# The 831 edge tiles of an attention stage, grouped 12, 54 times 15, 9 in place of 6, 55 times 15

**Trace summary.** How to read it: one execution, slowest core, us unless ns; L and a number is a source line. 1 busy time by engine, 2 the same in 40 slices (tenths; PEclk the granted TensorE clock), 3 DMA queues, 4 the chain that set the end, 5 groups by cost and what they waited for, 6 DMA issues and landing times.

```text
span 2096.5 us, 27157 instructions
## 1 busy us (share of the span) xinstructions
PE 1743.1 (83%) x8553; PEld 1452.7 (69%) x8553; DVE 1032.6 (49%) x2649; ACT 478.4 (23%) x927; POOL 1533.6 (73%) x1634
## 2 busy tenths in 40 slices
PE   3799989989989989899487888888787888787886
PEld 2687877878777777777366666666666766576765
DVE  7832222222222222222357676676676676666675
ACT  1122222222222222222112222222222222312222
POOL 6777777777777777777577777777777777777771
PEclk8999999999999999999679888899898889888898
DMA  5566555665565655664445555555554555545551
GB/s 156 146 188 162 164 166 159 169 165 166 163 166 158 164 163 161 164 164 137 110 125 136 144 139 133 139 144 136 144 136 132 144 143 136 145 133 136 144 141 40
DMA packets 299650, 307.04 MB, mean 146 GB/s; under 512 B 190374, under 2 KB 247630, under 8 KB 299503
## 3 DMA queue, kind: packets, MB, share of 16 engines
q0 software_dynamic: 77424, 214.93, 37.4%
q1 hardware_dynamic: 220364, 88.49, 16.2%
q10 hardware_dynamic: 1714, 1.84, 0.4%
HBM read 277.60 MB, written 27.45 MB: 146 GB/s over the span
## 4 chain that ended last, share of the span: by engine, by line
PE 27%; DVE 14%; POOL 4%; issue 4%; ACT 2%; DMA 0%; DVEq 0%; POOLq 0%
PE bank L1489 22%; POOL arena L1388 4%; DVE arena L1545 3%; PE bank L1454 1%; DVE bank L1650 1%; DVE arena L1656 1%; DVE arena L1654 1%; ACT L1505 1%; PE bank L1446 1%; DVE arena L1678 1%; DVE arena L1676 1%; DVE bank L1673 1%; DVE arena L1534 1%; ACT bank L1513 1%; DVE arena L1557 1%
## 5 line engine op out<-in xcount | busy, mean ns | idle before, releaser
L1388 POOL DMA_INDIRECT arena<-xp_dram,srcT x831 | 787.1, 947 | 270.5 <-issue 234.7
L335 POOL DMA_INDIRECT arena<-in_x,arena x782 | 743.1, 950 | 249.1 <-issue 221.2
L1489 PE MATMUL bank<-arena 128*128 128x264 f32 x2622 | 722.2, 428 | 18.8 <-DVE arena L1545 18.8
L571 PE MATMUL bank<-arena 128*128 128x257 f32 x2524 | 634.6, 387 | 23.1 <-DMA arena<-in_x,arena 22.9
L1489 PEld LDWEIGHTS bank<-arena 128*128 128x128 f32 x2622 | 534.7, 213 | 117.2 <-DVE arena L1545 24.2
L571 PEld LDWEIGHTS bank<-arena 128*128 128x128 f32 x2524 | 460.5, 192 | 85.3 <-DMA arena<-in_x,arena 22.7
L736 DVE TENSOR_TENSOR arena<-bank,arena 128x312 f32<-128x312 f32 x196 | 94.6, 483 | 575.1 <-PE bank L571 575.0
L1545 DVE TENSOR_TENSOR arena<-arena,bank 128x1280 f32<-128x1280 f32 (+1 forms) x167 | 244.7, 1465 | 0.0
L1534 DVE TENSOR_TENSOR arena<-bank,relS 128x375 f32<-128x375 f32 x167 | 90.4, 542 | 82.0 <-PE bank L1489 82.0
L514 PE MATMUL bank<-ident,arena 128*128 128x128 f32 x294 | 61.6, 291 | 71.9 <-ACT arena L639 37.4
L506 PEld LDWEIGHTS bank<-v_edge,arena 128*128 128x128 f32 x832 | 109.3, 192 | 5.5
(11 more groups left out here) (177 smaller groups left out, 1532.7 us busy)
## 6 DMA issues: line engine op xcount, KB each, us to landing
arena<-in_edge_attr SPq DMA_DIRECT2D x51, 512.0 KB
arena<-adst_dram SPq DMA_DIRECT2D x887, 1.0 KB
arena<-xp_dram,srcT POOLq DMA_INDIRECT x831, 2.8
arena<-in_x,arena POOLq DMA_INDIRECT x782, 2.9
arena<-seg_dram SPq DMA_DIRECT2D x56, 192.0 KB
xp_dram<-arena SPq DMA_DIRECT2D x49, 132.0 KB
x_bias_dram<-arena SPq DMA_DIRECT2D x49, 128.0 KB
x_beta_dram<-arena SPq DMA_DIRECT2D x49, 128.0 KB
```

The lines of the kernel that those rows point to most:

```text
L335: nc.gpsimd.indirect_dma_start(out=ring[:, r, t % BATCH, 0:D], out_offset=None, in_=x[:, :], in_offset=bass.IndirectOffsetOnAxis(ap=src0[: ...
L571: last = nc.tensor.matmul(SUM[c % 2][:, 0:D + 1], strips[:, t % STRIPS, at:at + P], ring[:, r, t % BATCH, 0:D + 1], start=(t == OPENS0[c]) ...
L1388: nc.gpsimd.indirect_dma_start(out=rows[:, held(t), :], out_offset=None, in_=xp_dram[:, :], in_offset=bass.IndirectOffsetOnAxis(ap=srcT[:, ...
L1489: last = nc.tensor.matmul(SUM[c % 2][:, 0:XROW], strips1[:, t % SPAN_TILES, at:at + P], rows[:, held(t), :], start=(t == OPENS[c]), stop=( ...
```

**Timings so far.**

- time, median of 3: 2102.78 us (2098.43 to 2103.84)
- the profiled execution: time, span: 2098.18 us, 2096.5 us
- busy over the span: PE, VectorE (DVE), GpSimd (POOL): 83%, 49%, 73%
- gathers of the attention stage (L1388): 831, first at 1014.1 us, last at 2053.3 us
- sums of the attention stage (L1489): 2622 matmuls, 722.2 us busy
- chain that ended last, by line: PE L1489 22%, POOL L1388 4%, DVE L1545 3%

**Computes.**

```python
xp = (x @ W).reshape(n, HEADS, C)
...
alpha = a_src[src] + a_dst[dst] + a_edge
alpha = jax.nn.leaky_relu(alpha, NEG_SLOPE)
m = jax.ops.segment_max(alpha, dst, num_segments=n)
...
ea = jnp.exp(alpha - m[dst])
den = jax.ops.segment_sum(ea, dst, num_segments=n)
attn = ea / (den[dst] + 1e-16)
msg = xp[src] * attn[:, :, None]
out = jax.ops.segment_sum(msg, dst, num_segments=n)
h = out.reshape(n, HEADS * C) + bias
y = x + h
```

**Patch.** The remainder of the 831 tiles is split between both ends. Groups before: one of 6, then 55 of 15. Groups after: one of 12, then 54 of 15, then one of 9. Both have 56 groups. Groups in the middle begin 6 tiles later than before; the first and the last group's rows are weighed in pieces of 6 and 6, and of 5 and 4. Everything else in the stage follows from COUNT.

```diff
         HELD = STEP * SLOTS1
-        COUNT = [USED % SPAN_TILES] + [SPAN_TILES] * (USED // SPAN_TILES)
+        LAST = 9
+        COUNT = [(USED - LAST) % SPAN_TILES] + [SPAN_TILES] * ((USED - LAST) // SPAN_TILES) + [LAST]
         SKIPPED = SPAN_TILES - COUNT[0]
```

**Effect.** About level: a run takes 0.34% more time than it did.

The kernel with groups of 12, 54 times 15 and 9 took 2109.38 us (median of 13 runs, 2103.36 to 2115.42); the kernel before took 2101.59 us (median of 13, 2098.18 to 2105.90). The ratio is 1.0034, with a 95% interval from 1.0024 to 1.0045: a small but real loss. The profiled execution of the changed kernel lies a little above its median: 2111.27 us, with a span of 2109.7 us. That of the kernel before, 2098.18 us, is the lowest of its 13. So the two profiles differ by 13.1 us where the medians differ by 7.8 us.

What follows compares the result with a forecast made beforehand. GpSimd's gathers and the loop of fronts, weighing and sums were taken to pace the attention stage almost equally. 7.5 - 5.2 - 0.5 = +1.8 us gave 2104.5 us, 8 times in 10 between 2097.0 and 2111.0.

Steps and rivals of the forecast that it cites:

- The start: Attention stage's third group: begins 6 tiles later and needs 6 more gathers, 6 x 1.25 = 7.5 us later.
- The end: Behind the last group's logits: 20 tiles stand in place of 26, so 6 tiles fewer give 5.2 us back.
- 0.5 us of a wait: At the stage's finish: about 0.5 us of the wait for the last piece may go.
- The price of a tile: TensorE's sums behind the last logits: 15 tiles (50 matmuls) in 12.98 us, 0.87 us a tile.
- The loop between: Fronts, weighing and sums in the middle groups: counts stay the same, pace about 19 us a group.
- a loop that the shifted order of strips and fronts makes 0.2 us longer per group: Rival in the middle groups: would cost some 10 us; no chance of its own given.
- GpSimd: Attention stage's gathers: 831 at 1.25 us each, never stopping, 18.8 us per 15; logits waited only 7 times in 56 groups.
- The strongest way to the other side: Rival: last group's final round takes 13 us, not 19, giving 6 us more, ending near 2098.5 us; no own chance given.

**Why the prediction was nearly right, and what it missed.**

The forecast was 2104.5 us, about 2 us more than before, with a range of 2097 to 2111; measured were 2109.38 us against 2101.59 us, 7.8 us more (ratio 1.0034), just outside the change of up to 0.3% that was given a chance of 0.70. Side and range held; the size of the loss did not, and its cause was not the one forecast. That the side held is luck: when the loop was brought back to its old pace, which is what the forecast assumed, the kernel took 2098.63 us, less than the kernel before and not 2 us more.

The main cause of the measured outcome: in the middle of the attention stage, 17 groups (a round, after which groups and node blocks stand to each other as before) took 324.2 us where they took 317.5 and 320.8 us before, because TensorE was granted a clock of 0.85 in place of 0.88 to 0.89 for the same instructions and no more idle time (56.5 us against 58 to 59 us). What the change moved is the place of the strips, the 0/1 matrices that VectorE builds for every 5 tiles: groups in the middle now begin 6 tiles later, the strips' tiles stay, and so the strips come one step of the program earlier against a group's front. With the change kept, and the strips alone put back to the place that they had before, the rounds took 320.8 and 317.6 us and the kernel 2098.63 us. That is 10.7 us less than the changed kernel, and a ratio of 0.9986 (0.9975 to 0.9996) to the kernel before.

- The start. Forecast: the third group needs 6 more gathers before its logits can run, 6 times 1.25 us, 7.5 us. Measured: its logits ran 55.6 us after the stage's first gather in place of 48.1 us, +7.5 us. Right.
- The end. Forecast: 6 tiles fewer behind the last group's logits, 5.2 us, and 0.5 us of a wait. Measured: 27.8 us from these logits to the end in place of 37.9 us, 10.1 us less. The side was right, the size little more than half. The last long run of sums took 6.6 us less (6.40 us in place of 12.98 us), not 5.2 us. Another 2.8 us is the last front itself: from the logits to that run it took 9.2 us before and 6.4 us after (2081.86 to 2088.25 us). The price of a tile had been taken from the sums alone. The forecast's 0.5 us stood on no row; behind that run 0.7 us went.
- The loop between. This is the step that failed. The forecast took it as unchanged ("Fronts, matmuls and gathers stay the same in number"), and carried 19.0 us a group over as it was. Measured: 17.1 us more from the third group's logits to the last one's in the profiled executions. Of these, 10.2 us came in the two rounds in the middle, 0.3 us a group, and 7.2 us in the last five intervals (99.2 us in place of 92.0 us, at a granted clock of 0.83 in place of 0.91). The strips explain the rounds alone: with the strips put back the last five intervals took 99.0 us, and their cause stays open. The forecast did name a loop that the shifted order of strips and fronts makes 0.2 us longer per group, as a way to lose 10 us, but held it unlikely. The number of instructions had stayed; what one costs had not.
- GpSimd. Forecast: it never stops, and the loop just keeps up with it. It did not stop after the change either. Before, the loop was only just as quick as GpSimd: the last-but-one group's logits ran 1.0 us behind the landing of their last gather. So a loss in the loop had no slack to go into; after the change those logits ran 19.3 to 19.6 us behind.
- The strongest way to the other side had the last round of the loop run at TensorE's 0.87 us a tile once GpSimd is out of the way, 13 us in place of 19. Measured between the last two groups' logits: 18.0 us in place of 19.0. The chain that ended last does not stay with the sums there: from 2074.2 to 2079.6 us it runs through the norms of a block that closes, on VectorE and ScalarE.

What the runs do not settle is what picks the round. Early strips in the kernel of 6 and 55 times 15 cost nothing (2100.67 us), nor did they in a kernel of 7, 54 times 15 and 14, whose middle groups follow the code of the changed kernel (2100.17 us, rounds of 317.5 us). Nor did they with 12 and 9 when each strip was built 4 steps ahead of its use and not 9 (2100.33 us). The changed kernel itself, with one added wait that held it for some 11 us in the middle, ran a round of 317.4 us behind the wait in both profiled executions, and in one of them a stretch that takes 21.1 us in the long round took 18.77 us ahead of the wait already. Without any edit, two of the changed kernel's 13 executions took only 2103.4 and 2103.9 us, at a granted clock of 0.92 over the whole execution, where ten of the others had 0.909 to 0.915. So the same loop can run in more than one round. That early strips let it fall into the long one with 12 and 9 is shown by their removal, and again by a kernel that had them from tile 240 on (17 groups in 323.6 and 324.25 us, 2110.96 us). Why 12 and 9 and not 7 and 14, is open, and so is what sets it in a single execution.

**What to carry to other kernels.**

Where two engines pace a loop about equally, a regrouping that keeps the number of instructions can still change the loop's pace, since it moves small steps against each other and TensorE's granted clock with them. Compare whole rounds of the loop (here 17 groups), with their busy time, idle time and granted clock side by side: the same instructions, no more idle and a lower clock say that the loss lies in the clock and not in a wait. When a change moves a cut, ask which other periods in the program it shifts against (here groups of 15 against strips of 5), and restore that shift alone before the change is dropped: here the split was worth a little (0.9986) once the strips were back in place.

**What the runs showed of the hardware.**

What TensorE does within a group does not settle the clock that it is granted there. The same 69 instructions of one group took 21.14 us at a granted clock of 0.76 and 18.73 us at 0.91 within one execution, with nearly the same idle (1.69 and 1.75 us) ahead of the 22 matmuls that made the difference (7.37 us against 5.06 us). In a second execution of the same program they took 18.77 us at 0.91 where the first took 21.14 us. Still, long and short rounds came back within 0.1 us: 324.18 and 324.27 us in the changed kernel, 324.25 us in the kernel with early strips from tile 240, 317.41 to 317.50 us in five other kernels; others lay between. No length is kept for good: behind the added wait the stretch of 18.73 us took 21.29 us again when it came back one round later, with nothing done to it there. Matmuls run at two levels: 6 of them took 1.58 us or 2.99 us, 0.26 or 0.50 us each, about as 2.4 GHz stands to 1.2 GHz.

The Trainium skill, page "TensorE: Matmul & The Clock Gate", section "What's actually happening", says that a monitor of TensorE's activity switches the clock between half and full, and that it is free-running: "it doesn't reset when your kernel starts". The two levels agree with this trace. That a loop may fall into step with such a beat, and so repeat a long or a short round, would fit the repeated rounds, and a start that differs from one execution to the next would fit the two executions that parted, but it is an argument and no run here shows the beat itself.
